# Last layer of a fused decoder: own-context keys and values in the state space's block, the query product in the attention's block, the sigmoid by Exp

## The chip, the cores and the metric

The kernel runs as one program on the 8 cores of one Trainium2 chip, without any exchange between them. The time is the device time in microseconds (us) of the slowest core; three executions of the kernel before took 1123.01 to 1151.52, median 1123.02. Each core has TensorE (matrix products; PE in the profile, its weight loads PEld), VectorE (DVE), ScalarE (ACT), GpSimd (POOL) and SyncE, which issues the transfers (SP). Two levels of TensorE's clock occur in the profile, 2.4 GHz (granted clock 1.00) and 1.2 GHz (0.50).

## The reference, cut to what matters

The input x is 2 x 512 x 128 (batch, token, channel), the context 2 x 77 x 128. Four layers follow one another, each `x = x + f(layernorm(x))` for a mixer, an attention over the context and a feed-forward part. The change is in the last layer, in its first two parts:

```python
def _L3_attn_ref(x, Wd, bd, Wb, bb, Wc, bc, Wo, bo, A):
    delta = jax.nn.softplus(x @ Wd + bd)
    dbar = jnp.mean(delta, axis=-1, keepdims=True)
    Bt = x @ Wb + bb
    Ct = x @ Wc + bc
    sA = jax.nn.sigmoid(jnp.mean(A, axis=0))
    a = 1.0 - dbar
    b = dbar * Bt * sA
    # h = h * a[t] + b[t] over the tokens t, 16 states
    y = jnp.sum(hs * Ct, axis=-1, keepdims=True) * x
    return y @ Wo + bo

def _L3_xattn_ref(query, key_value, Wq, bq, Wk, bk, Wv, bv, Wo, bo):   # 16 heads of 8
    q = query @ Wq.T + bq; k = key_value @ Wk.T + bk; v = key_value @ Wv.T + bv
    scores = einsum(q, k) / sqrt(8)
    s = jnp.where(scores >= 0, scores + 1.0, 1.0 / (1.0 - scores))
    attn = s / jnp.sum(s, axis=-1, keepdims=True)
    return (attn @ v) @ Wo.T + bo

x = x + _L3_attn_ref(_layernorm(x), ...)
x = x + _L3_xattn_ref(_layernorm(x), ctx, ...)
x = x + _L3_ffn_ref(_layernorm(x), ...)
```

## The kernel before, in words

Every core computes a whole batch item (512 tokens, as 4 tiles of 128 tokens on the partitions) up to the last layer; four cores share one batch item and do the same work. After the state space a token no longer depends on others, so from there each core goes on with its own 128 tokens, `x_own`.

The program is a row of blocks. In a block every engine has its own list of instructions, in the order in which the code writes them, with waits on semaphores (`wait_ge`) and increments (`then_inc`) between engines; at a block's end all engines meet. There is no planner. The blocks at the end of the program are: normalisation of x (`normalise`, with three dummy products, L218), the state space (`state_space`), normalisation of the own tile, a projection block (`project`: keys, values, query of the own context attention), `own_context_attention`, normalisation, and routing with experts.

**State space.** TensorE projects the 512 tokens with three matrices (L2057 to L2060; 128, 16 and 16 outputs), places the output bias (L2062) and gathers the own tile (L2064). VectorE adds a bias and takes the absolute value (L2122, L2123). ScalarE takes the sigmoid of 16 values (L2090), copies Bt (L2095), and computes the softplus's logarithm with exp (L2100) and ln (L2105), each with a table load ahead. VectorE adds the positive part (L2146), TensorE takes the mean over 128 channels into 16 rows (L2070), VectorE builds b (L2152) and a (L2153), scans over the tokens (L2154) and multiplies by Ct (L2158), TensorE sums over the 16 states (L2082), and VectorE weights the own tile's product (L2162 to L2166).

**Own-context attention.** In `project`, ScalarE copies keys and query out of the PSUM banks, and VectorE spreads the keys over 16 heads by a mask (L370, 128 x 1232) and adds the value bias (L357). The attention has four groups of four heads: TensorE multiplies query and spread keys (L1669), VectorE takes `min(s, 0) - 1` (L1706) and its reciprocal (L1715), ScalarE the positive part (L1744), GpSimd the difference of both (L1736), TensorE transposes it (L1684), ScalarE copies the transposed group (L1749), TensorE multiplies by the values (L1676). Then come the division by the sum (L1723), a transpose (L1691), the output product (L1694) and its bias (L1695), and the add to `x_own` (L1728).

A product of 32-bit numbers is two records in the trace, so `x8` is four products; a transpose is one record. `keep_busy(core, n, bank)` issues n products of 512 columns whose result nobody reads (a dummy); the program before has the helper and uses it in other blocks.

## Time and profile before

| | |
|---|---|
| median of three executions | 1123.02 us (1123.01 to 1151.52) |
| the profiled execution | 1127.34 us |
| its slowest core (core 2), span | 1125.6 us (the others 1112.9 to 1124.0) |
| TensorE busy, core 2 | 968.6 us (86%) |
| VectorE, ScalarE, GpSimd busy | 670.5, 578.6, 452.0 us |
| state space to the attention's add, core 2 | 1070.16 to 1113.45 us |

The span runs from the first to the last instruction of a core; the execution's own time holds what lies around it. The order of the lists decides what is on the path here: in the timeline an engine's row says in brackets how long the engine was idle before it, and which operation of which engine ended that. "issue" and "PEq" are time in which the engine waited for nothing that the profile shows. The share of busy time says little for a stretch in which the engines take turns.

### The profile page before, as it was taken

The numbers are of one execution on the slowest core, as the hardware profiler recorded it, in microseconds if no ns is written. First come the engines' busy times: TensorE is split into PE (matmuls) and PEld (weight loads), VectorE is DVE, ScalarE is ACT, GpSimd is POOL, SyncE is SP. The second block draws the span as 40 slices with busy tenths as digits, with TensorE's granted clock in tenths as the row PEclk, the third lists the DMA queues.
The fourth block names the chain that finished last, engine by engine and source line by source line (L and its number), as shares of the span: only waits on it lengthen the run. The fifth ranks groups of instructions, "written<-read, shape, count | busy, mean of one in ns | idle before, by whom it ended". The sixth has DMA issues, their size and how long they took to land. (4 is left out here: it accounts for less than half of the span.)

```text
span 1125.6 us, 15486 instructions; the slowest of 8 cores (1112.9 to 1125.6 us)
## 1 busy us (share of the span) xinstructions
PE 968.6 (86%) x5042; PEld 533.3 (47%) x5067; DVE 670.5 (60%) x1765; ACT 578.6 (51%) x1176; POOL 452.0 (40%) x427
## 2 busy tenths in 40 slices
PE   7887587788888878889969999999899999998856
PEld 2444342344444444546724444556444445564624
DVE  3565466999999983841147644275276442753545
ACT  3564124788888772344212977515229775152331
POOL 5000104888888861610017533263075332630301
PEclk9899699999999888899989999999999999999765
DMA  3400703000000000600010000020110000003000
GB/s 83 132 1 16 247 1 149 1 1 1 1 1 1 1 1 2 242 1 1 1 55 1 1 1 1 1 75 1 71 61 1 1 1 1 1 1 150 1 1 3
DMA packets 8290, 36.92 MB, mean 33 GB/s; under 512 B 913, under 2 KB 1425, under 8 KB 6802
## 3 DMA queue, kind: packets, MB, share of 16 engines
q1 hardware_dynamic: 8210, 35.93, 9.2%
q8 instruction: 41, 0.67, 0.2%
q14 instruction: 39, 0.32, 0.1%
HBM read 35.86 MB, written 0.07 MB: 32 GB/s over the span
## 5 line engine op out<-in xcount | busy, mean ns | idle before, releaser
L202 POOL TENSOR_TENSOR rstd<-spread,minus_half 128x4 f32<-128x4 f32 (+1 forms) x18 | 17.5, 972 | 363.3 <-DVE spread L171 275.0
L1199 DVE CUSTOM_DVE_ANT_0 w_e<-bank,key_add 128x512 f32<-128x512 f32 x128 | 87.0, 682 | 111.4 <-PE bank L1108 111.4
L1189 POOL TENSOR_SCALAR w_e<-w_e,xn 128x512 f32<-128x512 f32 x128 | 87.4, 692 | 122.0 <-DVE xn L1207 121.7
L959 POOL TENSOR_SCALAR t_first<-t_s,t_best 128x512 bf16<-128x512 f32 x64 | 99.9, 1561 | 54.3 <-PE bank L739 21.4
L968 POOL TENSOR_SCALAR t_second<-t_s,t_best 128x512 bf16<-128x512 f32 x64 | 99.9, 1561 | 0.0
L1225 ACT ACTIVATE w_e<-w_e,xn 128x512 f32<-128x512 f32 x128 | 91.1, 720 | 1.2 <-DVE xn L1199 1.2
L1235 ACT ACTIVATE w_et<-bank 128x512 f32<-128x512 f32 x128 | 69.1, 593 | 37.3 <-PE bank L1117 37.3
L218 PE MATMUL bank<-const_sb 128*128 128x512 f32 x96 | 58.0, 752 | 33.0 <-PEq L1289 10.5
L1117 PEld LDWEIGHTS bank<-const_sb,w_e 128*128 128x128 f32 x512 | 54.8, 140 | 48.9 <-POOL w_e L1189 39.3
L721 PE MATMUL bank<-arena,const_sb 128*128 128x512 f32 x128 | 70.5, 634 | 7.1 <-POOL t_second L968 3.9
L1108 PE MATMUL bank<-arena 64*128 64x512 f32 x256 | 71.7, 639 | 3.2 <-PEq L268 1.9
L1117 PE MATMUL bank<-const_sb,w_e 128*128 128x128 f32 x512 | 69.9, 279 | 1.1 <-ACT w_et L1235 0.8
L322 POOL TENSOR_TENSOR arena<-rope_part,rope_swapped 128x512 f32<-128x512 f32 x48 | 62.3, 1321 | 19.0 <-DVE rope_swapped L345 17.8
L1129 PE MATMUL bank<-w_et,v 128*64 128x512 f32 x224 | 60.4, 618 | 0.0
L238 ACT ACTIVATE xn_t<-bank 128x256 f32<-128x256 f32 (+1 forms) x11 | 4.0, 364 | 97.3 <-PE bank L223 97.3
L1850 PE MATMUL bank<-xn_t,arena 128*128 128x512 f32 (+1 forms) x98 | 49.5, 628 | 3.5 <-ACT hid L1917 1.8
L1865 PEld LDWEIGHTS bank<-arena,hid 128*128 128x128 f32 (+1 forms) x392 | 46.5, 192 | 12.4 <-issue 5.7
L307 ACT ACTIVATE v<-bank 128x512 f32<-128x512 f32 (+1 forms) x20 | 11.9, 596 | 78.3 <-PE bank L289 78.3
L1865 PE MATMUL bank<-arena,hid 128*128 128x128 f32 (+1 forms) x392 | 48.8, 278 | 3.2 <-DVE hid L1964 1.8
L867 DVE MAX8 t_best<-t_s 128x8 f32<-128x512 f32 x64 | 43.6, 681 | 12.6 <-ACT t_s L989 12.6
L218 PEld LDWEIGHTS bank<-const_sb 128*128 128x128 f32 x96 | 21.3, 237 | 57.5 <-issue 57.5
L989 ACT ACTIVATE t_s<-bank 128x512 f32<-128x512 f32 x64 | 37.6, 588 | 19.8 <-PE bank L727 19.8
(403 smaller groups left out, 2185.1 us busy)
## 6 DMA issues: line engine op xcount, KB each, us to landing
arena<-in_ffn SPq DMA_DIRECT2D x8, 1024.0 KB, 9.5
arena<-in_relative SPq DMA_DIRECT2D x16, 448.0 KB, 10.8
arena<-in_cross SPq DMA_DIRECT2D x8, 896.0 KB, 11.1
arena<-in_self SPq DMA_DIRECT2D x8, 512.0 KB, 6.4
small_sb<-in_early SPq DMA_DIRECT2D x1, 1945.5 KB, 13.7
arena<-in_ffn SPq DMA_DIRECT2D x4, 409.0 KB, 6.7
small_sb<-in_late SPq DMA_DIRECT2D x1, 1504.5 KB, 6.7
arena<-in_first SPq DMA_DIRECT2D x1, 1028.0 KB, 9.1
```

The source lines that it names most:

```text
L218: nc.tensor.matmul(core.bank[7][:], ident, core.warm, start=True, stop=True)
L322: nc.gpsimd.tensor_tensor(dst, rope[2][:, n % RING, :nd], rope[3][:, n % RING, :nd], ALU.add).then_inc(sig["rope_done"].sem, sig["rope_don ...
L721: nc.tensor.matmul(s_bank[u % NS][:], flip, bias(4 * g + j, qt), start=True, stop=False)
L959: nc.gpsimd.tensor_scalar(first_mask[:, u % 2, :], s_sb[:, u % NW, :], best[:, u % NL, 7:8], None, ALU.is_ge).then_inc(sig["first_masked"] ...
L968: nc.gpsimd.tensor_scalar(second_mask[:, u % 2, :], s_sb[:, u % NW, :], best[:, u % NL, 15:16], None, ALU.is_ge).then_inc(sig["second_mask ...
L1108: nc.tensor.matmul(s_bank[(u + h) % NS][:], q[rows(h), p, qt * P:(qt + 1) * P], k[rows(h), p, :], start=True, stop=True).then_inc(sig["s_d ...
L1117: ins = nc.tensor.transpose(t_bank[u % NT2][:, c * P:(c + 1) * P], e_sb[:, u % NE, c * P:(c + 1) * P], ident)
L1189: nc.gpsimd.tensor_scalar(e, e, rden[:, u:u + 1], 1.0, ALU.mult, ALU.mult).then_inc(sig["norm_rows"].sem, sig["norm_rows"].step())
L1199: nc.vector.tensor_tensor_reduce(out=e_sb[:, u % NE, :], in0=s_bank[u % NS][:], in1=key_add, scale=-scale, scalar=3.0e38, op0=ALU.add, op1 ...
L1225: nc.scalar.activation(e, e, ACT.Exp, bias=least[:, u:u + 1], scale=-1.0, accum_out=den[:, u:u + 1]).then_inc(sig["exp_done"].sem, sig["ex ...
L1235: nc.scalar.activation(e_t[:, (2 * p + h) % NTS, :, qt * P:(qt + 1) * P], t_bank[u % NT2][:].rearrange("p (k q) -> p k q", q=P), ACT.Copy) ...
L1865: ins = nc.tensor.matmul(out, hid[:m, r % 2, c, t * P:(t + 1) * P], down(c), start=c == 0, stop=c == nch - 1 and row is None)
```

## The change

- **State space, ScalarE and VectorE.** The sigmoid becomes `1 / (1 + exp(-a))`: ScalarE does the exponential (L2106), VectorE adds one and takes the reciprocal. ScalarE's copy of Bt moves behind the logarithm, and VectorE's scaling of Bt by the sigmoid behind the sum that it gives to TensorE. The output product waits for that copy, since it takes over its bank.
- **State space, own-context keys and values.** TensorE computes both (L2078, L2079) behind the gather of the own tile; ScalarE copies them at the end of its list; GpSimd, which had nothing to do in this block, spreads the keys over the heads (L2141) and adds the value bias (L2143).
- **Attention.** The block `project` is gone; the query product is the attention's first instruction, and ScalarE's copy of it releases the scores. The output bias is placed before the last group's values.
- **Dummies.** One behind keys and values, three behind the output product of the state space (L2084 ff), and in the attention one behind the query product, two behind the scores, and one ahead of each of the other three groups' transposes.

```diff
@@ own_context_attention, tensor
+            nc.tensor.matmul(core.bank[4][:, :P], q_from[0], q_from[1], start=True, stop=True).then_inc(
+                sig["mm_done"].sem, sig["mm_done"].step())
+            keep_busy(core, 1, core.bank[7])
+            pe.wait_ge(sig["q_taken"].sem, sig["q_taken"].at(1))
             for g in range(GROUPS):
-                nc.tensor.matmul(core.bank[g][:, :GH * KC], q, keys[:, heads(g), :].rearrange("p h k -> p (h k)"),
+                nc.tensor.matmul(core.bank[g][:, :GH * KC], q[:], keys[:, heads(g), :].rearrange("p h k -> p (h k)"),
                                  start=True, stop=True).then_inc(sig["s_done"].sem, sig["s_done"].step())
...
+            keep_busy(core, 1, core.bank[7])
             for g in range(GROUPS):
 
+                keep_busy(core, 1, core.bank[7])
                 pe.wait_ge(sig["exp_done"].sem, sig["exp_done"].at(g + 1))
...
+            nc.tensor.matmul(y_bank, core.ones_row[0:1, :], bo, start=True, stop=False)
             values(GROUPS - 1).then_inc(sig["pv_done"].sem, sig["pv_done"].step())
...
-            nc.tensor.matmul(y_bank, o_t[:], wo, start=True, stop=False)
-            nc.tensor.matmul(y_bank, core.ones_row[0:1, :], bo, start=False, stop=True).then_inc(
+            nc.tensor.matmul(y_bank, o_t[:], wo, start=False, stop=True).then_inc(
                 sig["y_done"].sem, sig["y_done"].step())
@@ own_context_attention, scalar
+            act.wait_ge(sig["mm_done"].sem, sig["mm_done"].at(1))
+            nc.scalar.activation(q[:], core.bank[4][:, :P], ACT.Identity, bias=q_from[2]).then_inc(
+                sig["q_taken"].sem, sig["q_taken"].step())
@@ state_space, tensor
+            nc.tensor.matmul(core.bank[3][:, :KC], w["l3x_wk"], w["ctx_t"], start=True, stop=True)
+            nc.tensor.matmul(core.bank[3][:KC, P:P + C], w["ctx_t"], w["l3x_wv"], start=True, stop=True).then_inc(
+                sig["q_taken"].sem, sig["q_taken"].step())
+            keep_busy(core, 1, core.bank[7])
             for b in range(B):
...
-            pe.wait_ge(sig["act_done"].sem, sig["act_done"].at(1))
+            pe.wait_ge(sig["act_done"].sem, sig["act_done"].at(B))
             nc.tensor.matmul(core.bank[2][:, :C], own_t[:], w["ss_wo"], start=True, stop=True).then_inc(
                 sig["y_done"].sem, sig["y_done"].step())
+            keep_busy(core, 3, core.bank[7])
@@ state_space, scalar
-            nc.scalar.activation(sa[:], core.bank[6][:S, 0:1], ACT.Sigmoid).then_inc(
+            nc.scalar.activation(sa[:], core.bank[6][:S, 0:1], ACT.Exp, scale=-1.0).then_inc(
                 sig["max_done"].sem, sig["max_done"].step())
-            for b in range(B):
-
-                act.wait_ge(sig["mm_done"].sem, sig["mm_done"].at(b + 1))
-                nc.scalar.activation(bt[:, b, :], core.bank[2 + b][:S, :], ACT.Identity, bias=w["ss_bb"][:S, :]).then_inc(
-                    sig["act_done"].sem, sig["act_done"].step())
...
                 nc.scalar.activation(low[:, b, :], low[:, b, :], ACT.Ln, bias=1.0).then_inc(
                     sig["exp_done"].sem, sig["exp_done"].step())
+            for b in range(B):
+
+                act.wait_ge(sig["mm_done"].sem, sig["mm_done"].at(b + 1))
+                nc.scalar.activation(bt[:, b, :], core.bank[2 + b][:S, :], ACT.Identity, bias=w["ss_bb"][:S, :]).then_inc(
+                    sig["act_done"].sem, sig["act_done"].step())
...
+            act.wait_ge(sig["q_taken"].sem, sig["q_taken"].at(1))
+            nc.scalar.activation(own_k[:], core.bank[3][:, :KC], ACT.Identity, bias=w["l3x_bk"]).then_inc(
+                sig["k_taken"].sem, sig["k_taken"].step())
+            nc.scalar.activation(own_v[:], core.bank[3][:KC, P:P + C], ACT.Copy).then_inc(
+                sig["v_taken"].sem, sig["v_taken"].step())
+
+        @block.gpsimd
+        def _(pool):
+
+            pool.wait_ge(sig["k_taken"].sem, sig["k_taken"].at(1))
+            nc.gpsimd.tensor_tensor(own_keys[:], wide(own_k[:], H, 1), wide(w["mask8"], KC, 2), ALU.mult)
+            pool.wait_ge(sig["v_taken"].sem, sig["v_taken"].at(1))
+            nc.gpsimd.tensor_tensor(own_v[:], own_v[:], w["l3x_bv"][:KC, :], ALU.add)
@@ state_space, vector
-            dve.wait_ge(sig["act_done"].sem, sig["act_done"].at(B))
-            for b in range(B):
-                link(dve, nc.vector.tensor_scalar(bt[:, b, :], bt[:, b, :], sa[:], None, ALU.mult))
+            link(dve, nc.vector.tensor_scalar(sa[:], sa[:], 1.0, None, ALU.add))
+            link(dve, nc.vector.reciprocal(sa[:], sa[:]))
...
+            dve.wait_ge(sig["act_done"].sem, sig["act_done"].at(B))
+            for b in range(B):
+                link(dve, nc.vector.tensor_scalar(bt[:, b, :], bt[:, b, :], sa[:], None, ALU.mult))
@@ decoder, last layer
-            project(core, [(k[:], w["l3x_wk"], w["ctx_t"], w["l3x_bk"], None, None),
-                           (v[:KC, :], w["ctx_t"], w["l3x_wv"], None, w["l3x_bv"][:KC, :], None),
-                           (q[:], w["l3x_wq"], core.xn_t[:, :P], w["l3x_bq"], None, None)],
-                    spread=(0, keys[:], wide(k[:], H, 1), wide(w["mask8"], KC, 2)))
```

ScalarE's list in the state space, before (`ss_a` is the sigmoid's input, `delta_low` the softplus's inner part):

```order
L2090 ACT_TABLE_LOAD
L2090 ACTIVATE ss_a<-bank 16x1
L2095 ACTIVATE ss_bt<-bank,small_sb 16x512
L2100 ACT_TABLE_LOAD
L2100 ACTIVATE delta_low<-delta_low 128x512
L2105 ACT_TABLE_LOAD
L2105 ACTIVATE delta_low<-delta_low 128x512
L2109 ACTIVATE own_t<-bank 128x128
```

and in the changed kernel:

```order
L2106 ACT_TABLE_LOAD
L2106 ACTIVATE ss_a<-bank 16x1
L2111 ACTIVATE delta_low<-delta_low 128x512
L2116 ACT_TABLE_LOAD
L2116 ACTIVATE delta_low<-delta_low 128x512
L2121 ACTIVATE ss_bt<-bank,small_sb 16x512
L2125 ACTIVATE own_t<-bank 128x128
L2128 ACTIVATE ss_ct<-bank,small_sb 16x512
L2132 ACTIVATE k_own<-bank,small_sb 128x77
L2134 ACTIVATE v_own<-bank 77x128
```

One load of three is gone, the copy of Bt stands behind the second of the remaining, and keys and values are the last entries.

TensorE's list in the changed kernel's state space, from the gather of the own tile on (L126 is the dummy; before, L2064 is followed directly by L2070, L2076 and L2082, which are now L2085, L2091 and L2098):

```order
L2075 MATMUL bank<-small_sb,xn 128x128 x4
L2078 MATMUL bank<-const_sb,small_sb 128x77
L2079 MATMUL bank<-small_sb,const_sb 77x128
L126 MATMUL bank<-const_sb 128x512
L2085 MATMUL bank<-delta_in,const_sb 16x512
L2091 MATMUL bank<-small_sb,own_t 128x128
L126 MATMUL bank<-const_sb 128x512 x3
L2098 MATMUL bank<-const_sb,ss_h 128x1 x4
```

The key and value products and a dummy now stand ahead of the mean, and three dummies ahead of the sum over states.

TensorE's list in the attention, from the query product to the second group's values (in this order view each entry is one product or one transpose):

```order
L1668 MATMUL bank<-xn_t,small_sb 128x128
L126 MATMUL bank<-const_sb 128x512
L1673 MATMUL bank<-keys_own,q_own 128x308 x4
L126 MATMUL bank<-const_sb 128x512 x2
L1690 MATMUL bank<-const_sb,own_e 77x128 x4
L126 MATMUL bank<-const_sb 128x512
L1690 MATMUL bank<-const_sb,own_e 77x128 x4
L1680 MATMUL bank<-v_own,own_et 128x8 x4
L126 MATMUL bank<-const_sb 128x512
L1690 MATMUL bank<-const_sb,own_e 77x128 x4
L1680 MATMUL bank<-v_own,own_et 128x8 x4
```

Before, the list begins with the scores, and transposes and values follow one another without anything between.

## Rows read from the trace of the kernel before

**Rows 1.** The page's first line: span of the slowest core, and of all.

```profile
span 1125.6 us, 15486 instructions; the slowest of 8 cores (1112.9 to 1125.6 us)
```

**Rows 2.** Timeline, state space: start, us, engine, line, operation, [idle before, releaser].

```profile
1072.24 1.02 PE L2060 MATMUL bank<-xn_t,small_sb 128*16 128x512 f32 x2
...
1072.26 0.69 DVE L2123 SCALAR_TENSOR_TENSOR delta_low<-delta_in 128x512 f32<-128x512 f32 x1
...
1073.60 1.16 PE L2064 MATMUL bank<-small_sb,xn 128*128 128x128 f32 x8
1073.99 1.28 ACT L2100 ACT_TABLE_LOAD   x1
...
1075.29 0.63 ACT L2100 ACTIVATE delta_low<-delta_low 128x512 f32<-128x512 f32 x1
...
1077.23 0.63 ACT L2105 ACTIVATE delta_low<-delta_low 128x512 f32<-128x512 f32 x1
...
1077.97 0.69 DVE L2146 SCALAR_TENSOR_TENSOR delta_in<-delta_in,delta_low 128x512 f32<-128x512 f32 x1 [2.42 <-ACT delta_low L2105]
...
1078.71 1.89 PE L2070 MATMUL bank<-delta_in,const_sb 128*16 128x512 f32 x2 [3.95 <-DVE delta_in L2146]
...
1080.64 0.68 DVE L2152 TENSOR_TENSOR ss_bt<-bank,ss_bt 16x512 f32<-16x512 f32 x1 [1.98 <-PE bank L2070]
...
1081.95 1.21 DVE L2154 TENSOR_TENSOR_SCAN ss_h<-ss_decay,ss_bt 16x512 f32<-16x512 f32 x1
1083.19 0.68 DVE L2158 TENSOR_TENSOR ss_h<-ss_h,ss_ct 16x512 f32<-16x512 f32 x1
...
1083.93 1.86 PE L2082 MATMUL bank<-const_sb,ss_h 16*128 16x1 f32 x8 [2.60 <-DVE ss_h L2158]
```

**Rows 3.** Slice of 1 us: length, busy PE, PEld, DVE, ACT, POOL; PEclk; DMA, GB/s.

```profile
1078.00:1079.00 1.00, 0.29 (x1) 0.13 (x2) 0.66 (x1) 0.58 (x2) 0.00 (x0) 0.68 0.00 0
```

**Rows 4.** Timeline, from the own row's transposed copy to the attention's add.

```profile
1089.16 0.28 ACT L238 ACTIVATE xn_t<-bank 128x128 f32<-128x128 f32 x1 [10.58 <-PE bank L223]
...
1092.77 4.44 PE L1669 MATMUL bank<-keys_own,q_own 128*128 128x308 f32 x8 [1.50 <-PEq L268]
...
1104.36 0.83 POOL L1736 TENSOR_TENSOR own_e<-own_high,own_low 128x308 f32<-128x308 f32 x1 [1.10 <-DVE own_low L1715]
...
1106.89 3.42 PE L1676 MATMUL bank<-v_own,own_et 77*128 77x8 f32 x16
...
1112.33 0.79 PE L1695 MATMUL bank<-rows_sb 1*128 1x128 f32 x2
1113.16 0.29 DVE L1728 TENSOR_TENSOR x_own<-x_own,bank 128x128 f32<-128x128 f32 x1 [2.45 <-PE bank L1695]
```

**Rows 5.** Groups by line, 1064 to 1126: busy us, mean ns, idle before.

```profile
L1715 DVE RECIPROCAL own_low<-own_low 128x308 f32<-128x308 f32 x4 | 8.1, 2051 | 0.0
...
L1684 PE MATMUL bank<-const_sb,own_e 128*77 128x128 f32 x16 | 4.5, 435 | 2.7 <-POOL own_e L1736 2.7
```

**Rows 6.** Timeline, three dummies of an earlier normalisation, clock full.

```profile
1018.59 2.81 PE L218 MATMUL bank<-const_sb 128*128 128x512 f32 x6 [1.05 <-PEq L1426]
```

**Rows 7.** View of one line, three lines: min/median/max ns, first and last start.

```profile
L370 DVE TENSOR_TENSOR keys<-k,const_sb x3: 1442/2199/2200, 445.6 to 968.1; 128x1232 f32<-128x1232 f32 x3
...
L1530 DVE TENSOR_TENSOR p_s<-p_s,p_mx x8: 791/1495/1499, 454.1 to 481.4; 128x616 f32<-128x616 f32 x8
...
L1601 POOL TENSOR_TENSOR p_e<-p_e,p_rden x24: 1214/1216/1217, 460.0 to 1004.9; 128x616 f32<-128x616 f32 x24
```

**Rows 8.** Timeline of the second cross attention's projection.

```profile
741.31 5.05 POOL L322 TENSOR_TENSOR arena<-rope_part,rope_swapped 128x512 f32<-128x512 f32 x3
...
743.03 2.20 DVE L370 TENSOR_TENSOR keys<-k,const_sb 128x1232 f32<-128x1232 f32 x1
```

**Rows 9.** Core 1: the slice within its scores, and the transposes after (timeline).

```profile
1092.00:1093.00 1.00, 1.00 (x3) 0.34 (x1) 1.00 (x1) 0.19 (x1) 0.00 (x0) 0.65 0.00 0
...
1094.76 0.66 PE L1684 MATMUL bank<-const_sb,own_e 128*77 128x128 f32 x4 [1.71 <-POOL own_e L1736]
```

22 lines of the change are left out of this document (12 added, 10 removed).

## The prediction

> **What bounds the kernel now.** I read the page first, for where time can be had at all: the slowest core, core 2, has a span of 1125.6 us [rows 1], and the change touches only what lies between 1070 and 1113.5 us of it. There I read the timeline, since that stretch is one chain in which an engine works and the others wait. In the state space [rows 2] the chain is: VectorE's absolute value (ends 1072.95), then on ScalarE the copy of Bt, a table load, exp, a table load, ln (ends 1077.86), then VectorE's sum (ends 1078.66), TensorE's mean over partitions, VectorE's two products and scan (1080.64 to 1083.87), TensorE's sum over states, and the own row. The slices of one microsecond say what else is paid: TensorE has nothing to do for 3.95 us before the mean, its granted clock falls from full (2.4 GHz) to half (1.2 GHz) in the slice 1078 to 1079 [rows 3], and it is at half from there to the end. So the mean of 512 columns takes 1.89 us where the like product of L2060 took 1.02 at full clock [rows 2]. In the own-context block [rows 4, 5] VectorE's four reciprocals (8.1 us) set the pace up to the last weights, which GpSimd delivers at 1105.19, and TensorE at half clock then needs 5.12 us more, to 1110.31. All times are of core 2 where no other is named.
>
> **The change, part by part.**
>
> *ScalarE's order.* Of three table loads two remain, and Bt's copy comes after ln. The first load (Exp now) runs from 1070.16 beside the projections. The exponential can start when VectorE delivers at 1072.95, instead of 1075.29: exp 0.63, load 1.28, ln 0.63 and the handoffs as in the rows end at 1075.57, and the sum on VectorE at 1076.37 instead of 1078.66 [rows 2]. **Gain 2.3.** The two small operations on the sigmoid (1 + e, reciprocal) run on VectorE before 1075.6, where it waits anyway; if they came late they cost at most 0.3. Bt's scaling (0.47) moves behind the sum and is covered by the mean. The row shows the activation 0.02 us behind the end of its load, so I price a load at 1.28. The Trainium skill (ScalarE: Activation LUTs, What ACT_TABLE_LOAD costs) counts about 2.66 us per switch, and (the same page, Table sets) has a set that holds both exp and ln. By the first the gain would be 1.4 larger and by the second 1.3 larger; the trace has 1.28 and a load between exp and ln, and the compiled order of the change has that load again.
>
> *TensorE in the state space.* Key and value products (two of the kind of L2064, 0.29 each) and one dummy follow at 1074.76. A dummy at full clock costs 0.94: three take 2.81 [rows 6]. That ends at about 1076.3, just as the sum arrives (1076.4). The idle 3.95 us are gone, so I take the clock as still full: the mean costs 1.02, not 1.89. **Gain 0.9**; bounds 0 (clock fallen all the same) and 0.9. Then the output product (0.3) and three dummies, to about 1080.6: VectorE's chain of 3.23 us, from 1077.46, would end at 1080.7, so they are covered, by 0.1 only. At half clock that cover is gone (below). The sum over states, eight records, drops from 1.86 to about 1.1, by L2064's eight in 1.16 at full: **gain 0.75**, bounds 0 and 0.8.
>
> *GpSimd beside the scan.* The spread of keys over heads leaves VectorE (off the path of the block it leaves) for GpSimd. The key copy is ScalarE's fourth after ln and ends near 1077.3. No row has 1232 elements on GpSimd: by L1601 (1.22 for 616) it is 2.4, by the L1736 row (0.83 for 308) 3.3 [rows 4, 7]. L1601 also has a broadcast operand; the spread has two. I take 2.9, from 1077.4 to 1080.3. For the block's end (near 1082) this is early enough. But the scan would start at 1078.8, inside it. Rows show what that may do: VectorE's L1530 takes 0.79 at its fastest and 1.50 in the median, and L370, the very spread, 1.44 or 2.20 [rows 7]; the long L370 at 743.03 lies where GpSimd was in tensor-tensor operations begun before [rows 8]. If the scan is held the same way it ends about 1.1 behind the release, at 1081.4 instead of 1080.0, and the value bias on GpSimd (0.35 by the same rate) comes ahead of the product with Ct, so that this ends near 1082.3 instead of 1080.7. **Loss 1.5**; bounds 0 (no hold) and 2.1 (spread of 3.3). I take the hold, since both nearest rows show it, although neither is a scan. The Trainium skill (SBUF — State Buffer, Who interferes with whom) states the rule behind it: a VectorE instruction with two SBUF inputs contends with a GpSimd instruction that reads SBUF, and the later one waits for the whole instruction. The rows of L1530 and L370 agree; by that rule the scan, with two SBUF inputs, is held.
>
> *Into the own-context block.* One block fewer. From the row's copy (ends 1089.44) to the scores (1092.77) it was 3.33 [rows 4]. Now: 0.29 boundary, the query product, ScalarE's copy of it beside a dummy, scores. After the normalisation, in which TensorE has one transpose in about 4 us, I take half clock: 0.6 for the product (two records of L1695's kind less the tail) and 1.7 for the dummy (the 1.89 of the mean less its tail), 2.55. **Gain 0.8**; at full clock it is 1.8. Product, dummy, scores and two more dummies then make some 10 us in which TensorE never stops. On core 1 the clock rose inside 4.2 us of scores alone and core 1's next four transposes took 0.66 [rows 9], against 1.1 at half (16 in 4.5) [rows 5]; on core 2 4.44 us of scores did not lift it. With more than twice that I expect it to rise, during the scores or shortly after. For the scores themselves **0.3** (bounds 0 and 0.9: two late first banks); the reciprocals don't depend on it.
>
> *Tail of the block.* From the last weights on: four transposes 0.6, two groups of values (eight records each, about 1.0), the bias product 0.3, moved ahead, where it lies on TensorE's path once more but short: 2.6 instead of 5.12, **gain 2.5**. At the end one pair less (L1695, 0.72) and transpose and product at full clock: **gain 0.95** of the 3.14 from 1110.31 to 1113.45 [rows 4]. Three dummies between the groups cost nothing at full clock: transposes, values and dummy make 2.5 per group, against 2.05 for VectorE's reciprocal alone [rows 5] and some 0.4 for the step ahead of it, and the little that this is late is inside the 2.6. Normalisation, routing and experts behind are untouched; TensorE is idle again before them and I count no gain.
>
> **Sum:** 2.3 + 0.9 + 0.75 - 1.5 + 0.8 + 0.3 + 2.5 + 0.95 = 7.0. The profiled execution took 1127.34 and should take 1120.3. The median of the runs shown is 1123.02, 4.3 below that execution, so in their terms **1116.0**. No DMA and nothing before 1070 us changes; every core has the same tail, so the slowest stays the slowest.
>
> **The rivals.**
> - *No hold on VectorE.* Scan and products run beside GpSimd. For it: the scan is no tensor-tensor operation, and no row shows one beside GpSimd. Then the loss of 1.5 is gone: 8.5, 1114.5. Chance 0.22.
> - *The clock comes and goes.* It falls once more between the groups of the attention, as on core 1, where it fell after the scores. Each dummy and group then costs twice, and one such fall late in the block takes back 3 to 5 us. Gain 2 to 4.5: 1118.5 to 1121. Chance 0.16.
> - *The dummies become the path (slower).* If ten microseconds without a stop do not lift the clock, five dummies behind the scores' start cost 1.7 each, 8.5, against 2.7 us that TensorE was idle before its transposes [rows 5]: 5.8 lost, and the 0.3 and 2.5 not gained: 2.3 + 0.9 + 0.75 - 1.5 + 0.8 - 5.8 + 0.7 = 1.85 slower, 1124.9. If the clock also falls before the mean, the three dummies end near 1084 instead of 1080.6, and with 1.65 not gained it is 5 slower, 1128. It decides at whether the clock is full before the second dummy behind the scores. For it: core 2's own scores, 4.44 us at half. Against: core 1. Chance 0.07.
> - *Clock full throughout.* With the normalisation crossed at full, the entry gains 1 more and the scores 0.6: 10, 1113. Chance 0.06: the gap is as long as the one that [rows 3] shows to be enough.
>
> **Numbers.** The forecast holds 0.45. The remaining 0.04 are for other things, such as the place of the code. The range goes from 1112.5 (clock full, little hold) to 1120.5 (most of the second rival) and leaves out the slower rival and the end of the second. A difference of 2% is about what a measurement of this kernel can tell from no change; that is 22 us, and the whole stretch touched is 43. So: faster by over 2% 0.01, within 0.97, slower 0.02.
>
> **What the profile after would show.** Exp of ScalarE at about 1073.0 and VectorE's sum ending at 1076.4 (else the order is wrong). The mean at about 1.0 and the clock full in 1078 to 1080 (else the dummy is too short). GpSimd's spread with its length, and the scan with 1.2 us or about 2.8 by its record (the hold). Distance from the copied row to the scores 2.55 or 1.5. Clock back at full within the scores or the two dummies. From the last weights to the values' end 2.6. The prediction is wrong at the root if the stretch from the state space's first instruction to the add of the attention (43.3 us, 1070.16 to 1113.45) is not near 36.3.

## The result and the profile after

Nine executions of the changed kernel took 1117.11 to 1144.2 us, median 1118.87; nine of the kernel before, taken with them, 1123.01 to 1151.52, median 1126.52. Executions, and in a profile single cores, that ran at a lower clock than the others (there the record of the state space's mean is 1.22 us instead of 1.03) are left out of every comparison, and a ratio of "none" in the table below means that too few executions were left. The ratio is **0.9932, with a 95% interval of 0.9907 to 0.9956**: 7.6 us of 1123.02 (4.9 to 10.4). Forecast were 7.0 us and a median of 1116.0, in a range of 1112.5 to 1120.5. The median of 1118.87 is in it, 2.9 above the point: 1116.0 was reckoned from the 1123.02 of three executions, and the median of the nine that were taken with the change is 1126.52. By 2% this is no change, though the interval leaves 1 out.

The profiled execution took 1117.58 us (forecast: 1120.3), with core 0 as the slowest and not core 2, which "stays the slowest" by the prediction. The page's first line, which answers to [rows 1]:

```profile
span 1115.8 us, 15542 instructions; the slowest of 8 cores (1106.7 to 1115.8 us)
```

Since the kernel's time also holds what lies ahead of the change, and that differs by several microseconds between executions, the measure from here on is the **stretch**: from the state space's first table load to the end of the attention's add. It was 43.3 us in the kernel before on seven of its eight cores; on core 6 it was 42.6, since the mean took 1.18 us there and not 1.89, behind the same idle time of 3.95. The profile after has 35.8 to 35.9 on six cores, 35.3 on core 1 and 34.9 on core 4; the forecast said 36.3.

The state space after, core 0, from the timeline (start, us, engine, line, operation, idle before and what ended it). It answers to [rows 2]; the block's first table load starts at 1068.20:

```profile
1071.03 0.63 ACT L2111 ACTIVATE delta_low<-delta_low 128x512 f32<-128x512 f32 x1 [1.37 <-DVE delta_low L2153]
...
1071.68 1.28 ACT L2116 ACT_TABLE_LOAD   x1
...
1072.97 0.63 ACT L2116 ACTIVATE delta_low<-delta_low 128x512 f32<-128x512 f32 x1
...
1073.72 0.69 DVE L2175 SCALAR_TENSOR_TENSOR delta_in<-delta_in,delta_low 128x512 f32<-128x512 f32 x1 [0.27 <-ACT delta_low L2116]
...
1074.33 0.47 DVE L2180 TENSOR_SCALAR ss_bt<-ss_bt,ss_a 16x512 f32<-16x512 f32 x1
...
1074.46 1.03 PE L2085 MATMUL bank<-delta_in,const_sb 128*16 128x512 f32 x2 [0.39 <-DVE delta_in L2175]
...
1075.18 2.27 POOL L2141 TENSOR_TENSOR keys_own<-k_own,const_sb 128x1232 f32<-128x1232 f32 x1 [9.05 <-ACT k_own L2132]
...
1075.75 2.74 PE L126 MATMUL bank<-const_sb 128*128 128x512 f32 x6
...
1076.91 1.61 DVE L2186 TENSOR_TENSOR_SCAN ss_h<-ss_decay,ss_bt 16x512 f32<-16x512 f32 x1
...
1077.41 1.32 POOL L2143 TENSOR_TENSOR v_own<-v_own,small_sb 77x128 f32<-77x128 f32 x1
...
1078.56 0.72 DVE L2190 TENSOR_TENSOR ss_h<-ss_h,ss_ct 16x512 f32<-16x512 f32 x1
...
1079.33 1.05 PE L2098 MATMUL bank<-const_sb,ss_h 16*128 16x1 f32 x8 [0.84 <-DVE ss_h L2190]
```

Exp starts 2.83 us after the load's start (before: 5.13), and VectorE's sum L2175 ends at 6.21 (before: 8.50). The mean L2085 takes 1.03 instead of 1.89. GpSimd's spread of the keys, L2141, takes 2.27 and ends at 1077.45; the scan L2186 was begun at 1076.91 and ends at 1078.52, 1.61 instead of 1.21 and 1.07 behind the spread's end. The value bias L2143, 77x128 only, takes 1.32: it in turn ends behind the scan. The sum over states takes 1.05 instead of 1.86.

The attention after, same columns, which answers to [rows 4]:

```profile
1083.75 0.28 ACT L238 ACTIVATE xn_t<-bank 128x128 f32<-128x128 f32 x1 [8.49 <-PE bank L223]
...
1084.32 0.77 PE L1668 MATMUL bank<-xn_t,small_sb 128*128 128x128 f32 x2 [0.61 <-PEq L153]
...
1084.88 1.92 PE L126 MATMUL bank<-const_sb 128*128 128x512 f32 x2
...
1086.58 3.96 PE L1673 MATMUL bank<-keys_own,q_own 128*128 128x308 f32 x8
...
1089.28 2.07 DVE L1721 RECIPROCAL own_low<-own_low 128x308 f32<-128x308 f32 x1
...
1090.38 1.88 PE L126 MATMUL bank<-const_sb 128*128 128x512 f32 x4
...
1098.05 0.83 POOL L1742 TENSOR_TENSOR own_e<-own_high,own_low 128x308 f32<-128x308 f32 x1 [1.10 <-DVE own_low L1721]
...
1098.31 1.10 PE L126 MATMUL bank<-const_sb 128*128 128x512 f32 x2
...
1099.25 0.60 PE L1690 MATMUL bank<-const_sb,own_e 128*77 128x128 f32 x4
...
1100.58 0.48 PE L1694 MATMUL bank<-rows_sb 1*128 1x128 f32 x2
...
1100.99 1.06 PE L1680 MATMUL bank<-v_own,own_et 77*128 77x8 f32 x8
...
1103.73 0.29 DVE L1734 TENSOR_TENSOR x_own<-x_own,bank 128x128 f32<-128x128 f32 x1 [1.28 <-PE bank L1701]
```

From the copy's end (1084.03) to the scores it is 2.55 us instead of 3.33. Four slices of 1 us (length, busy PE, PEld, DVE, ACT, POOL, granted clock, DMA share, GB/s), two around the scores' end and two at the block's end, show the granted clock; in the kernel before, on core 2, it is 0.50 in every slice from the scores to the add:

```profile
1089.00:1090.00 1.00, 1.00 (x3) 0.67 (x2) 1.00 (x2) 0.43 (x1) 0.00 (x0) 0.50 0.00 0
1090.00:1091.00 1.00, 1.00 (x4) 0.57 (x4) 1.00 (x1) 0.00 (x0) 0.00 (x0) 0.97 0.00 0
1102.00:1103.00 1.00, 0.38 (x2) 0.14 (x1) 0.29 (x1) 0.12 (x1) 0.00 (x0) 1.00 0.00 0
1103.00:1104.00 1.00, 0.49 (x2) 0.30 (x2) 0.27 (x1) 0.15 (x1) 0.00 (x0) 0.86 0.00 0
```

TensorE works without a stop from 1084.32 on, at half clock. The clock comes up at the end of the scores (0.97 in the slice 1090 to 1091) and is full until some point in 1103 to 1104. The last weights come at 1098.88, and the values end at 1102.05, 3.17 later (before: 5.12).

By landmarks, in us after the state space's first table load (before: core 2; after: core 0; cores 1 and 4 are up to 0.9 earlier from the last weights on):

| landmark | before | after |
|---|---|---|
| VectorE's sum ends | 8.50 | 6.21 |
| scan begins | 11.79 | 8.71 |
| product with Ct ends | 13.71 | 11.08 |
| own row ends | 16.41 | 12.96 |
| scores begin | 22.61 | 18.38 |
| last weights end | 35.03 | 30.68 |
| values end | 40.15 | 33.85 |
| add ends | 43.29 | 35.82 |

### The profile page after: what moved, and what is told of

Same layout as the page of the kernel before. It is cut to its first block and busy times, and to the rows that moved or that the text cites. A ratio compares the mean times of both kernels' runs of the same rounds, so it can differ in the third digit from the quotient of the medians.

```text
span 1115.8 us, 15542 instructions; the slowest of 8 cores (1106.7 to 1115.8 us)
## 1 busy us (share of the span) xinstructions
PE 974.8 (87%) x5087; PEld 530.9 (48%) x5087; DVE 669.5 (60%) x1765; ACT 577.3 (52%) x1176; POOL 455.5 (41%) x429
## 5 line engine op out<-in xcount | busy, mean ns | idle before, releaser
L322 POOL TENSOR_TENSOR arena<-rope_part,rope_swapped 128x512 f32<-128x512 f32 x48 | 62.2, 1320 | 19.1 <-DVE rope_swapped L345 17.8
L1016 ACT ACTIVATE t_et<-bank 128x512 f32<-128x512 f32 x64 | 38.2, 597 | 17.9 <-PE bank L758 16.7
```

The source lines that it names most:

```text
L322: nc.gpsimd.tensor_tensor(dst, rope[2][:, n % RING, :nd], rope[3][:, n % RING, :nd], ALU.add).then_inc(sig["rope_done"].sem, sig["rope_don ...
```

## The experiments

All runs are read by these landmarks. Between cores on which TensorE's clock changes at the same places they agree to some hundredths, so that a few tenths can be told; where it changes elsewhere, a core is up to 0.9 off. On the chips where the experiments ran, the work ahead of the stretch took longer on most cores than in the runs above (whole kernel 1144.73 to 1206.71 in after_again), so the ratios to the kernel before are wide and only stand beside: the single edits are told apart by the stretch, not by the kernel's time.

| run | edit against the changed kernel | stretch | ratio to before, 95% |
|---|---|---|---|
| after_again | none | 35.8 to 36.0 | 0.9969 (0.9895 to 1.0043) |
| b_order | kernel before + ScalarE's order | 40.2, on one core 41.1 | 1.0029 (0.9970 to 1.0089) |
| a_sigmoid | sigmoid by its own function | 35.8 to 36.2 | 0.9973 (0.9870 to 1.0076) |
| a_key_first | keys copied 1.3 us earlier | 36.0, 36.9 | 0.9976 (0.9914 to 1.0038) |
| a_no_hold | keys spread on VectorE | 34.5 to 35.7 | 0.9908 (0.9827 to 0.9989) |
| a_no_dummies | no dummies | 38.7 to 39.0 | none |
| a_attn_dummies_only | no dummies in the state space | 35.9 to 36.95 | none |
| a_no_entry_dummy | none behind the query product | 34.8 to 35.4 | none |
| a_no_group_dummies | none behind the scores or ahead of the groups | 38.4 to 39.0 | 0.9995 (0.9891 to 1.0099) |
| a_project | block `project` put back | 36.1 to 36.4 | none |
| a_rec_first | first reciprocal earlier | 35.3 to 35.8 | 0.9917 (0.9850 to 0.9985) |
| a_best2 | four edits together | 33.6, on two cores 38.2 | 0.9855 (0.9771 to 0.9940) |

**after_again**: the measure on the same chip.

> The changed kernel again, on the chip of the three others of this call, as their measure. Stretch from the state space's first load to the attention's add 35.8 on most cores, 34.9 to 36.2 on any that the chip does not hold back; ratio to before 0.993.

The stretch was 35.82 to 36.04 on all cores. On two of them it ended as above. On the other six the clock rose earlier and the last weights came 0.2 to 0.4 earlier, but transpose and output product ran at half clock again: from the values' end to the add 2.42 instead of 1.97. The two nearly cancel. So with all dummies in place the clock may or may not last to the add.

### The order of ScalarE's list, and the table

```diff
@@ state_space, scalar (kernel before)
-            for b in range(B):
-
-                act.wait_ge(sig["mm_done"].sem, sig["mm_done"].at(b + 1))
-                nc.scalar.activation(bt[:, b, :], core.bank[2 + b][:S, :], ACT.Identity, bias=w["ss_bb"][:S, :]).then_inc(
-                    sig["act_done"].sem, sig["act_done"].step())
...
                 nc.scalar.activation(low[:, b, :], low[:, b, :], ACT.Ln, bias=1.0).then_inc(
                     sig["exp_done"].sem, sig["exp_done"].step())
+            for b in range(B):
+
+                act.wait_ge(sig["mm_done"].sem, sig["mm_done"].at(b + 1))
+                nc.scalar.activation(bt[:, b, :], core.bank[2 + b][:S, :], ACT.Identity, bias=w["ss_bb"][:S, :]).then_inc(
+                    sig["act_done"].sem, sig["act_done"].step())
```

> The kernel before, with one part of the change: the copy of Bt behind the logarithm and its scaling behind VectorE's sum; the sigmoid stays, and so do three table loads. Read on the stretch from the state space's first table load to the attention's add (43.29 us on seven cores of the kernel before, 35.83 on most of the changed one). Theory (the copy's place makes the 2.3 us, not the table): VectorE's sum ends 6.2 us after the start instead of 8.50, since the second load fits between the sigmoid and the first VectorE result; the stretch is 41.0, or 40.1 if the shorter idle time also keeps the clock full for the mean (record 1.03 instead of 1.89). Rival (the removed load is what counts): the sum ends 7.5 to 8.5 after the start and the stretch is 42.3 to 43.3. Ratio to before 0.998 or 0.997 by the theory, 0.999 to 1.000 by the rival.

Timeline of its core 4, where the block's first table load starts at 1072.68:

```profile
1074.15 1.28 ACT L2095 ACT_TABLE_LOAD   x1
...
1074.78 0.69 DVE L2123 SCALAR_TENSOR_TENSOR delta_low<-delta_in 128x512 f32<-128x512 f32 x1
...
1075.51 0.63 ACT L2095 ACTIVATE delta_low<-delta_low 128x512 f32<-128x512 f32 x1
...
1078.19 0.69 DVE L2143 SCALAR_TENSOR_TENSOR delta_in<-delta_in,delta_low 128x512 f32<-128x512 f32 x1 [0.51 <-ACT delta_low L2100]
...
1078.94 1.03 PE L2070 MATMUL bank<-delta_in,const_sb 128*16 128x512 f32 x2 [1.66 <-DVE delta_in L2143]
```

With three loads still there, the second one (1074.15 to 1075.43) is done just as VectorE delivers (1075.47). The sum ends at 6.20, as in the changed kernel, and on three of the four cores compared the stretch is 40.2, on one (the mean at 1.89 there, behind the same idle time) 41.1. So the copy's place alone makes 2.3. TensorE's idle time is 1.66 us instead of 3.95 [rows 2], and on three of four cores the mean is at full clock behind it, without any dummy.

```diff
@@ state_space, scalar and vector
-            nc.scalar.activation(sa[:], core.bank[6][:S, 0:1], ACT.Exp, scale=-1.0)
+            nc.scalar.activation(sa[:], core.bank[6][:S, 0:1], ACT.Sigmoid)
...
-            link(dve, nc.vector.tensor_scalar(sa[:], sa[:], 1.0, None, ALU.add))
-            link(dve, nc.vector.reciprocal(sa[:], sa[:]))
```

> The changed kernel with the sigmoid taken by ScalarE's own function again (one more table load ahead of the exponential; VectorE's add and reciprocal on the 16 values gone). Theory: the load of 1.28 us lies between 1.5 and 2.75 us after the block's start, VectorE's first result comes at 2.8, so it costs nothing: sum at 6.2, stretch 35.8 to 35.9, ratio the changed kernel's (0.993). Rival: it is on the path and costs its length: sum at 7.5, stretch 37.1.

All landmarks up to the own row are those of the changed kernel (sum 6.21, product with Ct 11.09, own row 12.96), and so is the stretch. With the copy behind the logarithm, the exponential in the sigmoid's place bought nothing: the load that it saves lies beside TensorE's projections. The other order of the two edits was not run. With the copy still ahead, the exponential could follow it at 1073.99 instead of 1075.29 by [rows 2], an estimated 1.3; the two edits overlap, and the copy's place by itself makes the whole.

### The hold between GpSimd and VectorE

```diff
@@ state_space, scalar
+            act.wait_ge(sig["q_taken"].sem, sig["q_taken"].at(1))
+            nc.scalar.activation(own_k[:], core.bank[3][:, :KC], ACT.Identity, bias=w["l3x_bk"]).then_inc(
+                sig["k_taken"].sem, sig["k_taken"].step())
             for b in range(B):
 
                 act.wait_ge(sig["mm_done"].sem, sig["mm_done"].at(b + 1))
...
-            act.wait_ge(sig["q_taken"].sem, sig["q_taken"].at(1))
-            nc.scalar.activation(own_k[:], core.bank[3][:, :KC], ACT.Identity, bias=w["l3x_bk"]).then_inc(
-                sig["k_taken"].sem, sig["k_taken"].step())
```

> The changed kernel with ScalarE's copy of the own keys moved from the end of its list to right behind the logarithm, so that GpSimd's spread begins about 0.8 us earlier. Theory (the spread of keys holds VectorE's scan, whose record is 1.62 instead of 1.21): the spread, 2.27 us, then ends before the scan begins, the scan's record is 1.2 and the product with Ct ends 10.65 after the start instead of 11.09; stretch 35.4. Rival 1 (the longer scan comes from something else, such as the dummies on TensorE): scan 1.62 as before, stretch 35.8 or, as the copy of Bt is 0.3 later, 35.9. Rival 2 (the spread now meets VectorE's sum, with two inputs in SBUF, and holds that): the sum's record grows from 0.69 by up to 1 us and the stretch is 36 to 37.

Timeline of its core 5 (first table load at 1058.46):

```profile
1063.98 0.69 DVE L2175 SCALAR_TENSOR_TENSOR delta_in<-delta_in,delta_low 128x512 f32<-128x512 f32 x1 [0.28 <-ACT delta_low L2116]
1064.16 2.63 POOL L2141 TENSOR_TENSOR keys_own<-k_own,const_sb 128x1232 f32<-128x1232 f32 x1 [7.77 <-ACT k_own L2119]
...
1064.67 2.40 DVE L2180 TENSOR_SCALAR ss_bt<-ss_bt,ss_a 16x512 f32<-16x512 f32 x1
...
1067.11 0.68 DVE L2184 TENSOR_TENSOR ss_bt<-bank,ss_bt 16x512 f32<-16x512 f32 x1
...
1068.42 1.21 DVE L2186 TENSOR_TENSOR_SCAN ss_h<-ss_decay,ss_bt 16x512 f32<-16x512 f32 x1
```

The scan's record is 1.21, so the hold on it is gone, as the theory said (and in a_no_dummies it is 1.61 without a dummy on TensorE, so that rival 1 falls). But the kernel got slower in this place: the stretch is where rival 2 had it, yet not by the sum, which kept its 0.69. The spread was issued at 1064.16, and VectorE's scaling of Bt, L2180, which has one large input in SBUF and takes 0.47 otherwise, now takes 2.40: it ends 0.28 behind the spread (1066.79). The spread itself, begun beside the sum with its two SBUF inputs, took 2.63 instead of 2.27. The scan begins at 9.95 after the start instead of 8.71, and the product with Ct ends at 11.88 instead of 11.08. The Trainium skill (SBUF — State Buffer, Who interferes with whom) counts `tensor_scalar` among the operations that can take both of VectorE's SBUF ports in their fast mode and then contend with GpSimd; that L2180's 512 elements take 0.47 while the product L2184 of the same size takes 0.68 fits such a mode, and the record of 2.40 fits the rule that the later one waits for the whole instruction. In the changed kernel this scaling is over (1074.80) before the spread starts (1075.18).

```diff
@@ state_space, gpsimd and vector
-            pool.wait_ge(sig["k_taken"].sem, sig["k_taken"].at(1))
-            nc.gpsimd.tensor_tensor(own_keys[:], wide(own_k[:], H, 1), wide(w["mask8"], KC, 2), ALU.mult)
...
+            dve.wait_ge(sig["k_taken"].sem, sig["k_taken"].at(1))
+            nc.vector.tensor_tensor(own_keys[:, 0:8, :], wide(own_k[:], 8, 1), wide(w["mask8"][:, 0:8], KC, 2), ALU.mult)
             dve.wait_ge(sig["pv_done"].sem, sig["pv_done"].at(1))
@@ own_context_attention, tensor and vector
+                if g == 2:
+                    pe.wait_ge(sig["k_taken"].sem, sig["k_taken"].at(1))
...
+            nc.vector.tensor_tensor(keys[:, 8:, :], wide(k[:], 8, 1), wide(mask[:, 8:], KC, 2), ALU.mult).then_inc(
+                sig["k_taken"].sem, sig["k_taken"].step())
             lower(0)
```

> The changed kernel with the spread of keys taken off GpSimd: VectorE does heads 0 to 7 behind its product with Ct, where it waits for TensorE's sum over states, and heads 8 to 15 as its first instruction of the attention, where it waits for the scores; GpSimd keeps the value bias. Theory (the spread on GpSimd costs 0.45 by holding the scan, and nothing else hangs on where it is done): scan record 1.21, product with Ct ends 10.65 after the block's start instead of 11.09, the own row at 12.5, scores at 17.93, stretch (state space's first load to the attention's add) 35.4. Rival: VectorE's half of the spread is itself late for the sum over states (it takes 0.7 to 1.1, the wait is 1.15), the own row comes at 12.6 to 12.9 and the stretch is 35.5 to 35.8.

Timeline of its core 1:

```profile
1078.91 1.21 DVE L2188 TENSOR_TENSOR_SCAN ss_h<-ss_decay,ss_bt 16x512 f32<-16x512 f32 x1
...
1080.15 0.68 DVE L2192 TENSOR_TENSOR ss_h<-ss_h,ss_ct 16x512 f32<-16x512 f32 x1
1080.76 0.78 DVE L2195 TENSOR_TENSOR keys_own<-k_own,const_sb 128x616 f32<-128x616 f32 x1
...
1080.89 1.05 PE L2102 MATMUL bank<-const_sb,ss_h 16*128 16x1 f32 x8 [0.40 <-DVE ss_h L2192]
...
1085.87 0.80 DVE L1717 TENSOR_TENSOR keys_own<-k_own,const_sb 128x616 f32<-128x616 f32 x1 [1.14 <-PEq L153]
```

Scan 1.21, product with Ct at 10.64, own row at 12.52 instead of 12.96, scores at 17.8 to 17.95. Both halves of the spread lie in waits. So the hold costs 0.44 up to the own row. The stretch is 34.5 to 35.7, by when the clock rises and falls.

### The dummies

```diff
@@ state_space and own_context_attention, tensor
-            keep_busy(core, 1, core.bank[7])
...
-            keep_busy(core, 3, core.bank[7])
...
-            keep_busy(core, 1, core.bank[7])
             pe.wait_ge(sig["q_taken"].sem, sig["q_taken"].at(1))
...
-            keep_busy(core, 1, core.bank[7])
             for g in range(GROUPS):
 
-                keep_busy(core, 1, core.bank[7])
```

> The changed kernel without any of its dummies in the state space and the attention. Theory (they hold the clock, which pays for the last part): z's sum still at 6.2, mean 1.03 or 1.89, the sum over states 1.86 instead of 1.05, the entry to the scores 1.55 instead of 2.55 us since nothing stands between query product and scores, from the last weights to the values' end about 5.1 to 5.5 instead of 3.17, from there to the add 2.4 instead of 1.97: 35.8 + 0.4 + 0.8 - 1.0 + 2.2 + 0.45 = 38.7 (38.2 to 39.2). Rival 1 (the dummies only stand in the way, the order does everything): 34.8 to 35.5. Rival 2 (the clock rises by itself in the scores, as on one core of the kernel before, and only the state space pays): 36.0 to 36.7.

On the six cores compared the stretch is 38.7 to 39.0, as the theory had it (38.7). The scores begin at 17.9 to 18.2, the last weights come at 30.4 to 30.6, and from there to the values' end it is 5.75 to 5.93, more than the 5.1 to 5.5 expected; the mean, at 1.03, was 0.4 less than reckoned. Of the 7.5 us on the stretch, 4.4 come without any dummy, 3.1 with them.

```diff
@@ state_space, tensor
-            keep_busy(core, 1, core.bank[7])
...
-            keep_busy(core, 3, core.bank[7])
```

> The changed kernel without the four dummies of the state space (those of the attention stay). Theory (the three behind the output product keep the clock for the sum over states, the one ahead of the mean does nothing since the idle time left there is only 1.3 us): mean 1.03, sum over states 1.65 to 1.86 instead of 1.05, own row at 13.75 instead of 12.96, all behind it 0.8 later, stretch 36.6. Rival (the forecast's reason for the first dummy: without it the clock has fallen at the mean): mean 1.89, own row at 14.6, stretch 37.5.

Timeline of its core 0:

```profile
1094.75 1.03 PE L2084 MATMUL bank<-delta_in,const_sb 128*16 128x512 f32 x2 [1.26 <-DVE delta_in L2173]
...
1099.62 1.86 PE L2096 MATMUL bank<-const_sb,ss_h 16*128 16x1 f32 x8 [3.42 <-DVE ss_h L2188]
```

The mean is at full clock without the dummy ahead of it, on all eight cores, and the sum over states at half on seven. On six cores the stretch is 36.6 to 36.95 (on two, with an earlier rise of the clock in the scores, 35.9). The four dummies buy 0.8 up to the own row, at the sum over states, and nothing at the mean. They were taken out together, so how much of the 0.8 three alone would buy is not shown.

```diff
@@ own_context_attention, tensor
-            keep_busy(core, 1, core.bank[7])
             pe.wait_ge(sig["q_taken"].sem, sig["q_taken"].at(1))
```

> The changed kernel without the dummy behind the attention's query product. Theory (this dummy is on the path at half clock and isn't needed for the clock): from the transposed row's copy to the scores 1.55 instead of 2.55, the clock still full by the last weights, everything behind 1.0 earlier, stretch 34.8. Rival (the clock rises because TensorE never stops from the query product on, and with the gap it comes too late or not at all): scores at half clock to the end, 4.4, last weights to values' end 4 to 5.5 instead of 3.17, stretch 36 to 37.5.

The scores begin at 17.34 (1.04 earlier), the last weights come at 29.8, and from there to the values' end it is 3.17: full clock. But the stretch is 34.8 or 34.9 on two cores only and 35.2 to 35.4 on the six others, where the clock fell by the end. Its core 3, at the end:

```profile
1099.80 1.06 PE L1679 MATMUL bank<-v_own,own_et 77*128 77x8 f32 x8
...
1101.32 0.47 PE L1697 MATMUL bank<-const_sb,own_o 128*128 128x128 f32 x1 [0.46 <-DVE own_o L1728]
...
1102.16 0.79 PE L1700 MATMUL bank<-small_sb,own_ot 128*128 128x128 f32 x2 [0.37 <-ACT own_ot L1762]
```

Transpose 0.47 and output product 0.79, where the profile after has 0.33 and 0.49. So the dummy costs 0.9 ahead of the last weights. That it holds the clock to the add is not shown: after_again, on the same chip and with the dummy, has the same half clock at the end on six of eight cores. The stretch there is 35.8 to 36.0, 0.4 to 1.2 more than here.

```diff
@@ own_context_attention, tensor
-            keep_busy(core, 1, core.bank[7])
             for g in range(GROUPS):
-                keep_busy(core, 1, core.bank[7])
```

> The changed kernel without the dummy behind the scores and the four ahead of the groups' transposes (the one behind the query product and those of the state space stay). Theory (these five hold the clock to the end of the block, and little else in it does): the last weights come at the same time, 30.7 after the start, from there to the values' end about 5.5 instead of 3.17 and to the add 2.4 instead of 1.97: stretch 38.6. Rival 1 (the clock, once up, stays up with the block's own products): 0.3 less than now since the last dummy delays the last transposes by 0.3, stretch 35.5. Rival 2 (it falls part of the way): 36 to 38.

Timeline of its core 1, from the first group's transposes to the last group's values:

```profile
1118.74 0.66 PE L1688 MATMUL bank<-const_sb,own_e 128*77 128x128 f32 x4 [2.51 <-POOL own_e L1740]
...
1121.05 0.75 PE L1688 MATMUL bank<-const_sb,own_e 128*77 128x128 f32 x4 [1.65 <-POOL own_e L1740]
...
1121.59 1.72 PE L1680 MATMUL bank<-v_own,own_et 77*128 77x8 f32 x8
...
1126.76 1.71 PE L1680 MATMUL bank<-v_own,own_et 77*128 77x8 f32 x8
...
1129.12 1.88 PE L1680 MATMUL bank<-v_own,own_et 77*128 77x8 f32 x8
```

The first transposes are at full clock (0.66), the second take 0.75, and all behind is at half: values 1.72 where the profile after has 0.96. From the last weights to the values' end it is 5.75 to 5.94, and the stretch is 38.4 to 39.0. The clock rises in the scores without these five dummies; it does not stay up without them.

### Keys and values in the block before

```diff
@@ kernel (beside it: keys and values out of the state space, query product and its dummy out of the attention)
+            project(core, [(k[:], w["l3x_wk"], w["ctx_t"], w["l3x_bk"], None, None),
+                           (v[:KC, :], w["ctx_t"], w["l3x_wv"], None, w["l3x_bv"][:KC, :], None),
+                           (q[:], w["l3x_wq"], core.xn_t[:, :P], w["l3x_bq"], None, None)],
+                    spread=(0, keys[:], wide(k[:], H, 1), wide(w["mask8"], KC, 2)))
```

> The changed kernel with the block for keys, values and query put back (products, ScalarE's copies, the spread on VectorE as before the change), the state space without them, and no dummy behind a query product; order of ScalarE's list, exponential for the sigmoid and the other dummies as in the change. Theory (what moving keys and values brings is the entry, 0.8, less the hold of 0.45): product with Ct 10.65, from the row's copy to the scores 3.33 instead of 2.55, stretch 35.83 + 0.78 - 0.44 = 36.2. Rival 1 (moving them costs as much as it brings): 35.8 or less. Rival 2 (the query's dummy was needed for the clock's rise with this longer entry): last weights to values' end above 3.2, stretch 36.6 or more.

The product with Ct ends at 10.64, the own row at 12.52, and from the row's copy to the scores it is 3.33. The stretch is 36.1 to 36.4. Moving keys, values and query, with the dummy behind the query product, brings 0.78 at the entry and takes 0.44 by the hold: 0.34 in sum. Without that dummy the entry is 1.52 (a_no_entry_dummy): the move by itself brings 1.8 there, and the dummy takes 1.0 of it back.

### Two edits more, and all together

```diff
@@ own_context_attention, vector
             for g in range(GROUPS):
-                if g + 1 < GROUPS:
-                    lower(g + 1)
+                if g == 1:
+                    lower(1)
+                if 0 < g and g + 1 < GROUPS:
+                    lower(g + 1)
```

> The changed kernel with one thing more: in VectorE's list of the attention the first group's reciprocal stands ahead of the second group's minimum, which waits 0.55 us for its scores at half clock. Theory (VectorE's list sets the pace up to the last weights): reciprocals 0.9 earlier, last weights at 29.8 instead of 30.7, stretch 34.9. Rival (TensorE, with dummies at half clock, then sets the pace): the first transposes wait for the dummies, each group a little, last weights at 29.8 but values end at 33.5 to 33.8, stretch 35.4 to 35.8.

The first weights come 0.9 earlier (23.23), the last at 30.17, 0.5 earlier and not 0.9: the second minimum (0.4) now stands between the reciprocals, so only VectorE's wait of 0.55 is saved. The stretch is 35.3 on two cores and 35.8 on the six on which the clock falls before the end.

```diff
@@ own_context_attention, tensor (beside the edits of a_no_hold, a_no_entry_dummy and a_rec_first)
+                if g == GROUPS - 1:
+                    nc.tensor.matmul(y_bank, core.ones_row[0:1, :], bo, start=True, stop=False)
+                    nc.tensor.matmul(core.bank[7][:, :256], core.ident, core.warm[:, :256], start=True, stop=True)
+                else:
+                    keep_busy(core, 1, core.bank[7])
...
-            nc.tensor.matmul(y_bank, core.ones_row[0:1, :], bo, start=True, stop=False)
             values(GROUPS - 1)
```

> The changed kernel with all that helped: the keys spread on VectorE in its two waits (no hold on the scan), no dummy behind the query product, the first reciprocal ahead of the second minimum, and, new, the output bias's product moved ahead of the last group's dummy, which is halved to 256 columns. Theory (the gains add up: 0.45 for the hold, 0.9 for the entry dummy and 0.5 for the reciprocal up to the last weights, 0.3 for bias and dummy behind them, less 0.45 where the clock falls before the last product): stretch 33.9 to 34.5, ratio to before 0.991 to 0.992. Rival (fewer columns on TensorE, and the clock comes up later or falls between the groups): last weights to values' end 4 to 5.5, stretch 35.5 to 37.5.

On six cores the stretch is 33.6: 2.2 less than in the changed kernel. On cores 0 and 2 it is 38.2. Slices of core 0 (columns as above):

```profile
1108.00:1109.00 1.00, 0.09 (x1) 0.00 (x0) 1.00 (x3) 0.56 (x2) 0.77 (x1) 1.00 0.00 0
...
1110.00:1111.00 1.00, 1.00 (x8) 0.70 (x7) 1.00 (x2) 0.41 (x1) 0.47 (x1) 1.00 0.00 0
1111.00:1112.00 1.00, 1.00 (x4) 0.47 (x3) 1.00 (x1) 0.00 (x0) 0.36 (x1) 0.50 0.00 0
```

TensorE is busy 0.09 of the slice 1108 to 1109 and the clock is at half from 1111 on; from the last weights (28.85) to the values' end it then takes 6.94 instead of 2.80. On the six other cores it stays full. The second group's transposes, on core 0 and on core 1, from the timelines:

```profile
1109.12 0.66 PE L1695 MATMUL bank<-const_sb,own_e 128*77 128x128 f32 x4 [1.03 <-POOL own_e L1750]
...
1113.34 0.66 PE L1695 MATMUL bank<-const_sb,own_e 128*77 128x128 f32 x4 [0.85 <-POOL own_e L1750]
```

TensorE was idle 1.03 and 1.05 us before them on the two cores where the clock fell, 0.81 to 0.97 on the six others. That this idle time decides is not shown. Theory and rival each came on their cores, both outside their numbers (33.9 to 34.5, and 35.5 to 37.5). The ratio to before, 0.9855 (0.9771 to 0.9940), lies below that of after_again, but the intervals overlap, and a program ends with its slowest core: that it beats the changed kernel is not shown by the times.

## Why the prediction was right, point by point

The total was right: 7.0 forecast, 7.6 (4.9 to 10.4) measured in the kernel's time, 7.47 on the stretch (43.29 to 35.82). It is a sum of eight terms, of which two were clearly off, in opposite directions: the hold cost 1.05 less than written, and the tail brought 0.55 less. The six others are off by -0.03 together. That the total came within 0.5 is thus in part luck. The kernel's time alone would also have borne out any gain between 4.9 and 10.4. All differences are from the table of landmarks, core 2 before and core 0 after.

- **ScalarE's order: 2.3 forecast, 2.29 measured.** b_order shows that the copy's place is enough. The prediction gave both edits one sum; a_sigmoid shows that the saved load adds nothing to it.
- **The mean at full clock: 0.9 forecast, 0.79 measured** by the start of the scan. The dummy's part in it was wrong: the prediction let it fill the idle time, but b_order (three of four cores, idle 1.66) and a_attn_dummies_only (all eight, idle 1.26) have the mean at 1.03 without it.
- **The hold of the scan: 1.5 forecast, 0.45 measured.** This step was mis-sized. Its mechanism stands: the scan ended 1.07 behind the release, where 1.1 had been written, and with the spread elsewhere its record is 1.21. But that record is 1.61 and not the 2.8 that the prediction named as the sign of the hold. What failed is the spread's length and place. Taken was 2.9, between 2.4 and 3.3, starting at 7.24 after the block's start; measured were 2.27, below both ends, starting at 6.98. It ended at 9.25 instead of 10.1. The second part of the term also failed: the value bias did not come ahead of the product with Ct, since it was itself held by the scan (1.32 for 77x128), and the product lost only 0.04. By the Trainium skill (SBUF — State Buffer, Who interferes with whom) the one issued first holds the other for its whole length, and the rows here agree in both directions.
- **The sum over states: 0.75 forecast, 0.82 measured.** a_attn_dummies_only confirms that the dummies of this block make it (it leaves out the one ahead of the mean as well). They ended at 1078.49, ahead of the product with Ct (1079.28), so they were covered as said.
- **The entry: 0.8 forecast, 0.78 measured**, 2.55 us as written. In a_project it is 3.33 again.
- **The scores: 0.3 forecast, 0.12 measured.** The clock rose at their end on six cores, and earlier on cores 1 and 4.
- **From the last weights on: 2.5 forecast, 1.95 measured** (3.17 instead of 2.6). This step was mis-sized too, and part of it is a slip in adding: the parts written there (0.6, two groups of 1.0, 0.3) make 2.9, not 2.6. The last transposes start 0.37 behind the weights, since the dummy ahead of them starts at 1098.31 and they can start only at 1099.25; the prediction had put three such dummies at nothing and called their lateness part of its 2.6. From there 2.80 remain, of which 0.41 is the bias product. In a_best2, with that product ahead of a halved dummy, the whole is 2.80.
- **The end: 0.95 forecast, 1.17 measured** on core 0 and most others. after_again shows that this hangs on the clock: on six of its cores it is 0.72, by 2.42 us from the values' end to the add.

Of the rivals, *no hold* is refuted by a_key_first and a_no_hold. *The clock comes and goes* did not decide the time, but its milder form, a fall before the last two operations, is there in after_again at 0.45, and its full size is what a_best2 shows: 4.6 us each on two cores. *The dummies become the path* did not come: the clock rose within the scores or by their end on all cores, and a_no_group_dummies is 2.6 to 3.2 slower than the changed kernel. *Clock full throughout* did not come either: the clock fell in the normalisation, and the query product and its dummy ran at half (0.77 and 1.92).

What stays open is why the clock's rise falls into another place of the scores from core to core (the scores' record is 2.50 to 3.96 in the profile after). Nothing here settles it.

## What to carry over

A table load that ended before the data came cost nothing (a_sigmoid, a sum at 6.21 with and without it): look first at which instruction stands between the loads and what that waits for. Here the copy of Bt was worth 2.3 us and, once it was moved, the load none. Work that moves to an idle GpSimd should be placed by what VectorE issues meanwhile: in these runs a scan, and a one-input operation of 0.47 us, waited for its end, and VectorE's own waits for TensorE were the free place. Dummies should be taken out in small groups, each for itself: here the one ahead of the mean did nothing for the mean, the one behind the query product cost 0.9 and was not shown to bring anything, and the five behind the scores brought 2.6 to 3.2. And errors of terms can cancel in a sum, so the terms are to be read one by one.

## What the runs showed of the hardware that was not expected

- A one-input VectorE operation (L2180, 16x512 with a scalar per partition) that takes 0.47 us took 2.40 beside GpSimd's 128x1232 product, whereas VectorE's operations with a PSUM input and at most one from SBUF (L2184, L2185, in the profile after) kept their 0.68 and 0.67 beside the same product.
- It works the other way as well: GpSimd's addition of 77x128 took 1.32 us beside VectorE's scan, and 0.40 in a_no_hold, where it runs ahead of the scan. Its product of 128x1232 took 2.63 in a_key_first, begun beside VectorE's sum, instead of 2.27.
- GpSimd took 2.27 us for the 128x1232 product with two broadcast operands, less per element (1.84 ns) than for 128x308 without (0.83 us, 2.7 ns) and than for 128x616 with one (1.22 us, 1.98 ns) [rows 4, 7]: a size twice as large isn't twice as long.
- The mean stood at full clock behind an idle time of TensorE of 1.66 us in b_order on three of four cores and at half on the fourth; behind the 3.95 us of the kernel before it took 1.89 on seven cores and 1.18 on core 6. The same idle time does not give the same clock on every core.
